# Causal attention: row maxima of twelve of sixteen query blocks ahead of the scores, four beside them, and the diagonal mask added by VectorE

## Chip, cores and metric

One core of a Trainium2 chip runs the whole program. The metric is the device time of one execution in microseconds; the lower the better.

## What is computed

Two layers of a small network over 2 x 2048 tokens of width 256. The change lies in the causal attention of the first layer alone: 16 query heads of width 16 share 4 key and value heads.

```python
att = jnp.einsum('bsgmd,btgd->bgmst', q, k) / scale
causal = jnp.triu(jnp.ones((s, s), bool), 1)
att = jnp.where(causal, -jnp.inf, att)
att = jax.nn.softmax(att, axis=-1)
ctx = jnp.einsum('bgmst,btgd->bsgmd', att, v).reshape(b, s, DIM)
...
x = _layernorm(x + _L0_attn_ref(x, wq, wk, wv, wo), axis=-1)
x = _layernorm(x + _L0_ffn_ref(x, wr, br, w1, b1, w2, b2), axis=-1)     # mixture of experts
x = _layernorm(x + _L1_attn_ref(x, W_in, conv_w, conv_b, ...), axis=-1)  # state-space layer
x = _layernorm(x + _L1_ffn_ref(x, W1, b1, W2, b2), axis=-1)
```

## The kernel before

Attention works on 8 jobs (2 batches x 4 key heads, each with 4 query heads of 2048 rows), and each job has two halves. The maxima half multiplies each of 16 blocks of 128 query rows with its keys on TensorE into one of two banks of `mx_ps`, adds the diagonal mask by one more product, and lets VectorE reduce each bank to row maxima; at its end the maxima are turned by TensorE, split into three bfloat16 rows and sent through DRAM into three extra rows of `qa`. The scores half multiplies keys with queries and those extra rows, so that the maximum is already subtracted, ScalarE takes the exponential, GpSimd zeroes the future of diagonal blocks, and TensorE multiplies with the values; a job's last quarter (quad) is its last 512 query rows. The queues run one job apart: a first run has the maxima of job 0 alone, interleaved with the projections of the second batch; seven mixed runs have the scores of job n and the maxima of job n+1; a last run has the scores of job 7 alone. `schedule` and `only_max` give every engine the same order of units, and a job's scores wait for its extra rows. Attention ends before the next phase begins.

Of the kernel before, what the change touches and what calls it, by code (L numbers as in the profile page):

```python
# [9 lines left out]
ALU = mybir.AluOpType  # L10
# [3 lines left out]
P = 128  # L14
# [3 lines left out]
SEG = 512  # L18
# [38 lines left out]
INVERSE_STEP = (13, 22, 31, 6)  # L57
# [8 lines left out]
def attention_phase(nc, xT, wq, wkv, qk_parts, v_rows, shift_rows, ctx_rows, den_rows, inv_rows, ident_f, ident_b, tri_st, consts, consts_in, zero, later):  # L66
# [8 lines left out]
    for i in range(SBLK):  # L75
        T = (i + 1) * P
        if T <= SEG:
            m_units += [(i, (m, m + 1), 0, T) for m in (0, 2)]
        else:
            for m in range(GS):  # L80
                m_units += [(i, (m,), t, min(1024, T - t)) for t in range(0, T, 1024)]
    NM = len(m_units) + 1
# [8 lines left out]
    schedule, m_cost, e_cost, mi, turn_at = [], 0, 0, 0, None  # L91
    m_total = sum(len(h) * k + 120 for _, h, _, k in m_units)
    e_total = sum(GS * (SEG - cols(q, t) + 150) for q, t in steps)
    for e in range(NE):
        q, t = steps[e // GS]
        e_cost += SEG - cols(q, t) + 150
        schedule.append(("scores", e))
        if mi < len(m_units) and m_cost / m_total < M_LEAD * e_cost / e_total:
            m_cost += len(m_units[mi][1]) * m_units[mi][3] + 120
            schedule.append(("max", mi))  # L100
            mi += 1
        if mi == len(m_units) and turn_at is None:
            turn_at = len(schedule) + 6

        if e % GS == 3 and e > GS:
            schedule.append(("values", e // GS - 1))
            if steps[e // GS - 1][1] == (steps[e // GS - 1][0] + 1) * SB_PER_QUAD - 1:
                schedule.append(("norm", steps[e // GS - 1][0]))
        if e % GS == 2 and e // GS in INVERSE_STEP[:QUADS - 1]:
            schedule.append(("inverse", INVERSE_STEP.index(e // GS)))  # L110
    schedule += [("values", NSTEP - 1), ("norm", QUADS - 1)]
    inverse_at = schedule.index(("scores", INVERSE_STEP[QUADS - 1] * GS))
    schedule.insert(turn_at, ("turn", 0))
    only_max, pieces = [], [("qk", c) for c in range(3)] + [("v", a) for a in range(4)]
    parts = [(kind, x, n) for n in range(AHEAD, 2 * AHEAD) for kind, x in pieces]
    for u in range(len(m_units)):
        only_max.append(("max", u))
        if u % 3 != 2 and parts:
            only_max.append(parts.pop(0))
        for n in range(AHEAD, 2 * AHEAD):  # L120
            if u == ((n - AHEAD) * len(pieces) + 3) * 3 // 2 + 4:
                only_max.append(("rest", n))
    only_max.append(("turn", 0))

    with ExitStack() as ctx:
# [6 lines left out]
        mx = s.sb("mx", [P, GS, SBLK, 2])  # L132
# [32 lines left out]
        mx_filled, mx_read = s.sem("mx_filled"), s.sem("mx_read")  # L165
# [21 lines left out]
        def order(jm, je):  # L187
            if je is None:
                return only_max
            return [x for x in schedule if jm is not None or x[0] not in ("max", "turn")]  # L190

        with nc.Block() as block:
            @block.sync
            def _(sp):
                def load(j, u):
                    b_, g_ = j // GROUPS, j % GROUPS
                    tok = b_ * SEQ
                    for r, (qp, kp) in enumerate(QK_PAIRS):
                        sp.dma_start(qa[u][r * HD:(r + 1) * HD],
                                     qk_parts[qp, bass.ds(g_ * GS * HD, GS * HD), bass.ds(tok, SEQ)]  # L200
                                     .rearrange("(m d) n -> d m n", d=HD)).then_inc(loaded[u], 16)
                        sp.dma_start(ka[u][r * HD:(r + 1) * HD],
                                     qk_parts[kp, bass.ds(D + g_ * HD, HD), bass.ds(tok, SEQ)]
                                     ).then_inc(loaded[u], 16)
                    sp.dma_start(va[u][:, :, 0:HD],
                                 v_rows[bass.ds(tok, SEQ), bass.ds(g_ * HD, HD)]
                                 .rearrange("(a p) d -> p a d", p=P)).then_inc(loaded[u], 16)

                def shift(j, u):
                    sp.wait_ge(sh_done, j + 1)  # L210
                    sp.dma_start(shift_rows.rearrange("k a p -> a k p"), sh[:]).then_inc(sh_out, 16)
                    sp.wait_ge(sh_out, 16 * j + 16)
                    sp.dma_start(qa[u][KROWS:SROWS], shift_rows.rearrange("k (m i) p -> k m (i p)", m=GS)
                                 ).then_inc(sh_in[u], 16)
# [65 lines left out]
                def run(jm, je, um, ue):  # L280
                    if je:
                        spread_inverses(je - 1, QUADS - 1)
                        store(je - 1, QUADS - 1)
                    if je is not None:
                        for q in range(QUADS - 1):
                            spread_inverses(je, q)
                            store(je, q)
                            if q == 0 and je and je - 1 + NB < NG:
                                load(je - 1 + NB, (ue - 1) % NB)
                    if jm is not None:  # L290
                        shift(jm, um)
# [10 lines left out]
            def _(pe):  # L302
                def masked(ps, at, tri, stop=True):
                    return pe.matmul(ps[:, at:at + P], ident_b[:], tri[:], start=False, stop=stop)  # L304

                def max_unit(j, u, n):
                    i, heads, t0, T = m_units[n]
                    if n == 0:
                        pe.wait_ge(mx_read, j * NM + 1)
                    elif n >= 2:  # L310
                        pe.wait_ge(mx_read, j * NM + n)
                    for x, m in enumerate(heads):
                        for c in range(0, T, SEG):
                            w = min(SEG, T - c)
                            ps = mx_ps[:, n % 2, x * SEG + c:x * SEG + c + w]
                            diagonal = t0 + c + w == (i + 1) * P
                            mm = pe.matmul(ps, qa[u][0:KROWS, m, i * P:(i + 1) * P], ka[u][0:KROWS, t0 + c:t0 + c + w],  # L317
                                           start=True, stop=not diagonal)
                            if diagonal:
                                mm = masked(ps, w - P, tri_st)  # L320
                    mm.then_inc(mx_filled, 1)

                def turn_max(j):
                    pe.wait_ge(row_max, j + 1)
                    pe.wait_ge(mx_read, j * NM + NM - 1)
                    pe.transpose(mx_ps[:, 0, 0:P], mrow[:], ident_f[:]).then_inc(mx_filled, 1)
# [25 lines left out]
                def run(jm, je, um, ue):  # L352
                    if jm is not None:
                        pe.wait_ge(loaded[um], LOADS * (jm // NB + 1) if isinstance(jm, int) else LOADS * ((jm + 0) // NB + 1))
                    if je is not None:
                        pe.wait_ge(sh_in[ue], 16 * (je // NB + 1))
                    for kind, n, *x in order(jm, je):
                        if kind == "max":
                            max_unit(jm, um, n)
# [4 lines left out]
                        elif kind == "turn":  # L364
                            turn_max(jm)
                        elif kind == "scores":
                            scores(je, ue, n)
                        elif kind == "values":
                            values(je, ue, n)
# [121 lines left out]
            def _(dve):  # L491
# [14 lines left out]
                def max_unit(j, n):  # L506
                    i, heads, t0, T = m_units[n]
                    dve.wait_ge(mx_filled, j * NM + n + 1)
                    if len(heads) == 2:
                        src = mx_ps[:, n % 2].rearrange("p (h n) -> p h n", n=SEG)[:, :, 0:T]  # L510
                    else:
                        src = mx_ps[:, n % 2:n % 2 + 1, 0:T]
                    dve.tensor_reduce(mx[:, heads[0]:heads[-1] + 1, i, int(t0 > 0)], src, AX.X, ALU.max).then_inc(mx_read, 1)  # L513

                def shift(j):

                    dve.wait_ge(mx_read, j * NM + NM)
                    dve.tensor_reduce(mrow[:, 0:GS * SBLK], mx[:].rearrange("p m i c -> p (m i) c"), AX.X, ALU.max).then_inc(row_max, 1)
                    dve.wait_ge(mx_filled, j * NM + NM)
                    if j:  # L520
                        dve.wait_ge(sh_out, 16 * j)
                    t = mx_ps[0:GS * SBLK, 0, 0:P]
                    dve.tensor_scalar(sh[:, 0], t, -1.0, None, ALU.mult).then_inc(sh_hi, 1)
                    dve.wait_ge(sh_hi, j + 1)
                    dve.scalar_tensor_tensor(sh_rest[:], t, -1.0, sh[:, 0], ALU.mult, ALU.subtract).then_inc(mx_read, 1)
                    dve.wait_ge(mx_read, j * NM + NM + 1)
                    dve.tensor_copy(sh[:, 1], sh_rest[:]).then_inc(sh_mid, 1)
                    dve.wait_ge(sh_mid, j + 1)
                    dve.tensor_tensor(sh[:, 2], sh_rest[:], sh[:, 1], ALU.subtract).then_inc(sh_done, 1)
# [12 lines left out]
                def run(jm, je):  # L542
                    for at, (kind, n, *x) in enumerate(order(jm, je)):
                        if je and at == inverse_at:
                            inverse(je - 1, QUADS - 1)
                        if kind == "max":
                            max_unit(jm, n)
                        elif kind == "turn":
                            shift(jm)
# [1655 lines left out]
```

## Time and profile before

| | |
|---|---|
| median of 3 runs | 2866.05 us (2859.22 to 2870.51) |
| profiled execution, its own time | 2864.46 us |
| span of its trace | 2862.7 us |
| busy over the span | TensorE (PE) 77%, VectorE (DVE) 67%, ScalarE (ACT) 52%, GpSimd (POOL) 39% |
| maxima reductions (line 513) | 704, 661.4 us busy in all |
| first and last of them start at | 67.5 and 979.1 us |

The rows below are in microseconds from the start of the span, unless marked ns. Busy time of an engine is that of its instructions; products overlap in TensorE's pipe, so the durations of single products add up to more than the time that passes. "Idle before" is the time in which the engine stood still ahead of an instruction, with what released it.

### The profile page before, as it was taken

Reading aid. Unit: us, or ns where it says so; the run is one execution under the profiler, and the core shown is the slowest. Engines: PE = TensorE matmul, PEld = TensorE weight load, DVE = VectorE, ACT = ScalarE, POOL = GpSimd, SP = SyncE. Lnnn points to the kernel's source line nnn. Section 1 sums busy time; section 2 is a strip of 40 time slices with the busy share of each in tenths; the row PEclk is TensorE's granted clock in tenths of the full one; section 3 lists DMA queues with packets and bytes.
Section 4 is the critical chain, followed back from the end, with each engine's and each line's share of the span. In section 5 each row is a group of like instructions: output and inputs, shape, how many; then the busy total and the mean of one; then the engine's idle time right before and its main releaser. Section 6 shows DMA issues by size and latency. Waiting matters only on the chain. (4 is left out here: it accounts for less than half of the span.)

```text
span 2862.7 us, 35563 instructions
## 1 busy us (share of the span) xinstructions
PE 2202.1 (77%) x10298; PEld 977.4 (34%) x10299; DVE 1932.3 (67%) x2231; ACT 1500.8 (52%) x2619; POOL 1108.7 (39%) x971
## 2 busy tenths in 40 slices
PE   4679999999999985349999345577777878777676
PEld 2323333333333214336666121123232323232334
DVE  2678778687787603412222478999989898989981
ACT  2116766666666782012222247576766666676441
POOL 1101111101111110120000348989788888878640
PEclk7859999999999997679999667678787879797778
DMA  7840033032130005721110672424261525243410
GB/s 155 145 195 9 15 40 42 12 42 38 15 41 15 13 14 187 251 71 31 32 33 29 206 219 59 110 60 126 44 155 44 141 53 132 72 112 82 104 35 15
DMA packets 178368, 228.63 MB, mean 80 GB/s; under 512 B 51991, under 2 KB 110583, under 8 KB 177924
## 3 DMA queue, kind: packets, MB, share of 16 engines
q1 hardware_dynamic: 167306, 200.68, 29.7%
q10 hardware_dynamic: 7826, 17.61, 1.7%
q0 software_dynamic: 3072, 8.39, 0.9%
q8 instruction: 74, 1.21, 0.2%
q14 instruction: 90, 0.74, 0.1%
HBM read 162.53 MB, written 63.95 MB: 79 GB/s over the span
## 5 line engine op out<-in xcount | busy, mean ns | idle before, releaser
L513 DVE TENSOR_REDUCE att_mx<-att_mx_ps 128x1 f32<-128x1024 f32 (+5 forms) x704 | 661.4, 977 | 246.3 <-PE att_mx_ps L304 166.0
L440 ACT ACTIVATE att_prob<-att_st_ps 128x512 f32<-128x512 f32 (+3 forms) x1280 | 600.5, 537 | 319.5 <-PE att_st_ps L334 309.6
L2016 POOL TENSOR_TENSOR ssm_h<-ssm_du_s,ssm_b_sb 128x512 f32<-128x512 f32 x512 | 637.0, 1273 | 187.4 <-DVE ssm_hc L1902 136.0
L1846 DVE TENSOR_TENSOR_SCAN ssm_h<-ssm_decay,ssm_carry,ssm_h 128x512 f32<-128x512 f32 x448 | 549.7, 1270 | 52.6 <-POOL ssm_h L2016 36.5
L1717 ACT ACTIVATE ssm_decay<-ssm_delta_s,ssm_a_neg 128x512 f32<-128x512 f32 x512 | 350.7, 687 | 307.5 <-DVE ssm_h L1846 303.0
L317 PE MATMUL att_mx_ps<-att_ka,att_qa 96*128 96x512 bf16 (+3 forms) x1280 | 371.5, 365 | 80.2 <-DVE att_mx L513 48.6
L334 PE MATMUL att_st_ps<-att_qa,att_ka 99*128 99x512 bf16 (+3 forms) x1280 | 380.6, 353 | 32.9 <-ACT att_prob L440 19.5
L347 PE MATMUL att_acc_ps<-att_prob,att_va 128*32 128x512 f32 (+3 forms) x2560 | 300.8, 542 | 4.1 <-POOL att_prob L466 4.0
L1902 DVE TENSOR_TENSOR ssm_hc<-ssm_h,ssm_c_ps 128x2048 f32<-128x2048 f32 x128 | 290.0, 2265 | 2.1 <-PE ssm_y_ps L1594 1.2
L466 POOL TENSOR_SCALAR_AFFINE_SELECT att_prob<-att_prob 128x512 f32<-128x512 f32 x128 | 81.3, 635 | 480.2 <-ACT att_prob L440 480.2
L334 PEld LDWEIGHTS att_st_ps<-att_qa,att_ka 99*128 99x128 bf16 x1280 | 108.6, 97 | 345.2 <-ACT att_prob L440 242.8
L1620 PE MATMUL ssm_f_ps<-ssm_xT,ssmw_w_in 128*128 128x512 f32 x256 | 160.9, 762 | 85.0 <-ACT ssm_sz L1764 47.0
L317 PEld LDWEIGHTS att_mx_ps<-att_ka,att_qa 96*128 96x128 bf16 x1280 | 112.9, 100 | 215.3 <-DVE att_mx L513 121.9
L1594 PE MATMUL ssm_y_ps<-ssm_hc,ssmw_adds 128*32 128x512 f32 x1024 | 170.4, 744 | 14.7 <-DVE ssm_yt L1916 14.7
L470 POOL TENSOR_TENSOR att_post<-att_post 128x512 f32<-128x512 f32 x32 | 40.6, 1269 | 348.5 <-DMA att_post<-inv_rows 340.0
L1586 PE MATMUL ssm_c_ps<-ssm_bc,ssmw_sel 96*128 96x512 bf16 x128 | 59.1, 462 | 135.4 <-DVE ssm_hc L1902 135.3
L976 DVE TENSOR_TENSOR moe_hb<-moe_h_ps,moe_b 128x1024 f32<-128x1024 f32 x39 | 47.8, 1225 | 168.1 <-PE moe_h_ps L900 168.1
L1699 PE MATMUL ssm_fy_ps<-ffnw_w,ssm_hid 128*128 128x256 f32 x512 | 151.0, 449 | 8.4 <-ACT ssm_hid L1827 8.4
L1690 PE MATMUL ssm_g_ps<-ssm_x3T,ffnw_w 128*128 128x512 f32 x256 | 141.4, 681 | 17.9 <-ACT ssm_hid L1827 13.3
L918 PE MATMUL moe_y_ps<-moe_w,moe_hT 128*128 x624 | 144.1, 384 | 3.1 <-issue 1.9
L900 PE MATMUL moe_h_ps<-moe_w,moe_xT 128*128 x312 | 142.3, 599 | 0.6 <-ACT moe_xT L945 0.6
L1094 POOL DMA_INDIRECT comb_y<-done_rows,all_pos x8 | 7.8, 977 | 343.7 <-POOLq L35 341.6
(224 smaller groups left out, 2696.4 us busy)
## 6 DMA issues: line engine op xcount, KB each, us to landing
ssm_delta_s<-delta_rows SPq DMA_DIRECT2D x128, 256.0 KB, 4.5
ssm_du_s<-du_rows SPq DMA_DIRECT2D x128, 256.0 KB, 6.6
att_qa<-qk_parts SPq DMA_DIRECT2D x48, 256.0 KB, 10.0
moe_w<-in_ew ACTq DMA_DIRECT2D x1, 8192.0 KB, 23.3
moe_w<-in_ew SPq DMA_DIRECT2D x1, 8192.0 KB, 41.8
ssm_b_sb<-b_rows SPq DMA_DIRECT2D x128, 64.0 KB, 3.5
delta_rows<-ssm_delta SPq DMA_DIRECT2D x8, 1024.0 KB, 4.4
du_rows<-ssm_du SPq DMA_DIRECT2D x32, 256.0 KB, 5.0
```

Of the source, the lines that this page charges most:

```text
L317: mm = pe.matmul(ps, qa[u][0:KROWS, m, i * P:(i + 1) * P], ka[u][0:KROWS, t0 + c:t0 + c + w], start=True, stop=not diagonal)
L334: pe.matmul(ps, ka[u][0:SROWS, t * P:(t + 1) * P], qa[u][0:SROWS, m, q * SEG + c0:(q + 1) * SEG], start=True, stop=True).then_inc(st_fille ...
L347: mm = pe.matmul(acc_ps[32 * m:32 * m + 32, c0:SEG], va[u][:, t, :], prob[:, (n * GS + m) % PRING, c0:SEG], start=(t == 0), stop=(t == (q ...
L440: act.activation(prob[:, e % PRING, c0:SEG], st_ps[:, e % 3, c0:SEG], ACT.Exp, scale=HD ** -0.5).then_inc(exp_done, 1)
L513: dve.tensor_reduce(mx[:, heads[0]:heads[-1] + 1, i, int(t0 > 0)], src, AX.X, ALU.max).then_inc(mx_read, 1)
L1594: mm = pe.matmul(y_ps[j * NJ:(j + 1) * NJ], adds[:], hc[:, j], start=(g == 0), stop=(g == GROUP_S - 1))
L1620: mm = pe.matmul(f_ps[:], w_in[:, k, col:col + P], xT[:, k], start=(k == 0), stop=(k == KD - 1))
L1699: mm = pe.matmul(fy_ps[:, a // 2, (a % 2) * D:(a % 2 + 1) * D], hid[:, c % 2, a * P:(a + 1) * P], f_w2[:, c], start=False, stop=(c == FK - ...
L1717: act.activation(decay[:, k % DRING], delta_s[:, c % 2, j], ACT.Exp, scale=a_neg[:, k:k + 1]).then_inc(decay_done, 1)
L1846: dve.tensor_tensor_scan(h[:, k % RING], decay[:, k % DRING], h[:, k % RING], 0.0 if first else carry[:, k:k + 1], ALU.mult, ALU.add).then ...
L1902: dve.tensor_tensor(hc[:], h[:, r:r + JS], c_ps[:].unsqueeze(1).broadcast_to([P, JS, SEG]), ALU.mult).then_inc(hc_done, 1)
L2016: pool.tensor_tensor(h[:, k % RING], du_s[:, c % 2, j], b_sb[:, g], ALU.mult).then_inc(drive_done, 1)
```

## The change

The mask of the diagonal block is no longer added by a product: the four heads' diagonal blocks become one unit of 4 x 128 columns, which VectorE adds to the mask into SBUF and then reduces from there, and the other units lose the diagonal's columns. A job has 96 units in place of 88. The units of query blocks 0 to 11 (`ahead`) stay one job ahead; those of blocks 12 to 15 (`behind`) move into the job's own scores run, ahead of the next job's units, so that the first run lacks them and the last run has them. The maxima are turned and sent in two parts, and the scores of the last quad wait for the second part. The loads for a later job are cut into three pieces around it.

```diff
@@ -54,7 +54,10 @@
 SROWS = KROWS + 3
 PRING = 8
 M_LEAD = 1.1
-INVERSE_STEP = (13, 22, 31, 6)
+TURN_LAG = 6
+SPLIT = 3 * SB_PER_QUAD
+PARTS = (range(0, SPLIT), range(SPLIT, SBLK))
+INVERSE_STEP = (13, 24, 31, 6)
...
@@ -73,13 +76,13 @@
 
     m_units = []
     for i in range(SBLK):
-        T = (i + 1) * P
-        if T <= SEG:
+        T = i * P
+        if 0 < T <= SEG:
             m_units += [(i, (m, m + 1), 0, T) for m in (0, 2)]
-        else:
+        elif T:
             for m in range(GS):
                 m_units += [(i, (m,), t, min(1024, T - t)) for t in range(0, T, 1024)]
-    NM = len(m_units) + 1
+        m_units.append((i, tuple(range(GS)), T, P))
     steps = [(q, t) for q in range(QUADS) for t in range((q + 1) * SB_PER_QUAD)]
     NSTEP = len(steps)
     NE = NSTEP * GS
...
+    ahead = [u for u, (i, *_) in enumerate(m_units) if i in PARTS[0]]
+    behind = [u for u, (i, *_) in enumerate(m_units) if i in PARTS[1]]
+    NM, FIRST = len(m_units) + 2, len(ahead) + 1
...
+    m_order = behind + ahead
...
         e_cost += SEG - cols(q, t) + 150
         schedule.append(("scores", e))
-        if mi < len(m_units) and m_cost / m_total < M_LEAD * e_cost / e_total:
-            m_cost += len(m_units[mi][1]) * m_units[mi][3] + 120
-            schedule.append(("max", mi))
+        if mi < len(m_order) and m_cost / m_total < M_LEAD * e_cost / e_total:
+            _, heads, _, T = m_units[m_order[mi]]
+            m_cost += len(heads) * T + 120
+            schedule.append(("max", m_order[mi]))
             mi += 1
-        if mi == len(m_units) and turn_at is None:
-            turn_at = len(schedule) + 6
+            for part, last in ((1, behind[-1]), (0, ahead[-1])):
+                if schedule[-1] == ("max", last):
+                    turns[part] = len(schedule)
...
     schedule += [("values", NSTEP - 1), ("norm", QUADS - 1)]
-    inverse_at = schedule.index(("scores", INVERSE_STEP[QUADS - 1] * GS))
-    schedule.insert(turn_at, ("turn", 0))
+    for part in sorted(turns):
+        schedule.insert(turns[part] + TURN_LAG, ("turn", part))
     only_max, pieces = [], [("qk", c) for c in range(3)] + [("v", a) for a in range(4)]
     parts = [(kind, x, n) for n in range(AHEAD, 2 * AHEAD) for kind, x in pieces]
-    for u in range(len(m_units)):
+    for u in ahead:
         only_max.append(("max", u))
-        if u % 3 != 2 and parts:
+        if u % 2 and parts:
             only_max.append(parts.pop(0))
         for n in range(AHEAD, 2 * AHEAD):
-            if u == ((n - AHEAD) * len(pieces) + 3) * 3 // 2 + 4:
+            if u == (n - AHEAD) * 2 * len(pieces) + 9:
                 only_max.append(("rest", n))
+    assert not parts
     only_max.append(("turn", 0))
...
-        mx = s.sb("mx", [P, GS, SBLK, 2])
+        mx = s.sb("mx", [P, GS, SBLK, 3])
+        masked = s.sb("masked", [P, 2, GS, P])
...
         def order(jm, je):
             if je is None:
                 return only_max
-            return [x for x in schedule if jm is not None or x[0] not in ("max", "turn")]
+            return [x for x in schedule if jm is not None or x not in late]
+
+        late = [("max", u) for u in ahead] + [("turn", 0)]
+
+        def slots(jm, je):
+            numbered, n = [], 0
+            for kind, x, *more in order(jm, je):
+                numbered.append((kind, x, n, *more))
+                n += kind in ("max", "turn")
+            return numbered
+
+        def slot(je, n):
+            return n if je is None else je * NM + FIRST + n
...
+            return n % 2 if je is None else (FIRST + n) % 2
 
         with nc.Block() as block:
             @block.sync
...
+                def shift(j, u, part):
+                    n = 2 * j + part
+                    rows = slice(0, GS * SPLIT) if part == 0 else slice(GS * SPLIT, GS * SBLK)
+                    cells = slice(PARTS[part][0] * P, (PARTS[part][-1] + 1) * P)
+                    sp.wait_ge(sh_done, n + 1)
+                    sp.dma_start(shift_rows[:, rows].rearrange("k a p -> a k p"), sh[0:GS * len(PARTS[part])]).then_inc(sh_out, 16)
+                    sp.wait_ge(sh_out, 16 * n + 16)
+                    sp.dma_start(qa[u][KROWS:SROWS, :, cells], shift_rows[:, rows].rearrange("k (m i) p -> k m (i p)", m=GS)
                                  ).then_inc(sh_in[u], 16)
...
+                        fetch(je, ue, range(2), False)
                     if je is not None:
                         for q in range(QUADS - 1):
                             spread_inverses(je, q)
                             store(je, q)
-                            if q == 0 and je and je - 1 + NB < NG:
-                                load(je - 1 + NB, (ue - 1) % NB)
+                            if q == 0:
+                                fetch(je, ue, range(2, 4), False)
+                                shift(je, ue, 1)
+                                fetch(je, ue, range(4, 6), True)
                     if jm is not None:
-                        shift(jm, um)
+                        shift(jm, um, 0)
...
-                def masked(ps, at, tri, stop=True):
-                    return pe.matmul(ps[:, at:at + P], ident_b[:], tri[:], start=False, stop=stop)
-
-                def max_unit(j, u, n):
-                    i, heads, t0, T = m_units[n]
-                    if n == 0:
-                        pe.wait_ge(mx_read, j * NM + 1)
-                    elif n >= 2:
-                        pe.wait_ge(mx_read, j * NM + n)
-                    for x, m in enumerate(heads):
+                def max_unit(je, u, x, n):
+                    i, heads, t0, T = m_units[x]
+                    if je is not None or n >= 2:
+                        pe.wait_ge(mx_read, slot(je, n))
+                    for y, m in enumerate(heads):
+                        at = y * (P if len(heads) == GS else SEG)
                         for c in range(0, T, SEG):
                             w = min(SEG, T - c)
-                            ps = mx_ps[:, n % 2, x * SEG + c:x * SEG + c + w]
-                            diagonal = t0 + c + w == (i + 1) * P
-                            mm = pe.matmul(ps, qa[u][0:KROWS, m, i * P:(i + 1) * P], ka[u][0:KROWS, t0 + c:t0 + c + w],
-                                           start=True, stop=not diagonal)
-                            if diagonal:
-                                mm = masked(ps, w - P, tri_st)
+                            mm = pe.matmul(mx_ps[:, bank(je, n), at + c:at + c + w], qa[u][0:KROWS, m, i * P:(i + 1) * P],
+                                           ka[u][0:KROWS, t0 + c:t0 + c + w], start=True, stop=True)
...
                     mm.then_inc(mx_filled, 1)
 
-                def turn_max(j):
-                    pe.wait_ge(row_max, j + 1)
-                    pe.wait_ge(mx_read, j * NM + NM - 1)
-                    pe.transpose(mx_ps[:, 0, 0:P], mrow[:], ident_f[:]).then_inc(mx_filled, 1)
+                def turn_max(je, part, n):
+                    pe.wait_ge(row_max, 1 if je is None else je * 2 + 3 - part)
+                    pe.wait_ge(mx_read, slot(je, n))
+                    pe.transpose(mx_ps[:, bank(je, n), 0:P], mrow[:], ident_f[:]).then_inc(mx_filled, 1)
 
                 def scores(j, u, e):
                     q, t = steps[e // GS]
...
+                    for kind, n, at, *x in slots(jm, je):
                         if kind == "max":
-                            max_unit(jm, um, n)
+                            max_unit(je, um if n in ahead else ue, n, at)
                         elif kind == "qk":
                             piece_qk(x[0], n)
                         elif kind == "v":
                             piece_v(x[0], n)
                         elif kind == "turn":
-                            turn_max(jm)
+                            turn_max(je, n, at)
                         elif kind == "scores":
+                            if n == steps.index((QUADS - 1, 0)) * GS:
+                                pe.wait_ge(sh_in[ue], 32 * (je // NB) + 32)
                             scores(je, ue, n)
...
-                def max_unit(j, n):
-                    i, heads, t0, T = m_units[n]
-                    dve.wait_ge(mx_filled, j * NM + n + 1)
+                def max_unit(je, x, n):
+                    i, heads, t0, T = m_units[x]
+                    dve.wait_ge(mx_filled, slot(je, n) + 1)
+                    ps = mx_ps[:, bank(je, n):bank(je, n) + 1]
+                    if len(heads) == GS:
+                        dve.tensor_tensor(masked[:, i % 2], ps[:, 0, 0:GS * P].rearrange("p (h n) -> p h n", n=P),
+                                          tri_st[:].unsqueeze(1).broadcast_to([P, GS, P]), ALU.add).then_inc(mx_read, 1)
+                        dve.wait_ge(mx_read, slot(je, n) + 2)
+                        dve.tensor_reduce(mx[:, :, i, 2], masked[:, i % 2], AX.X, ALU.max).then_inc(diagonals, 1)
+                        return
                     if len(heads) == 2:
-                        src = mx_ps[:, n % 2].rearrange("p (h n) -> p h n", n=SEG)[:, :, 0:T]
+                        src = ps.rearrange("p o (h n) -> p (o h) n", n=SEG)[:, :, 0:T]
                     else:
-                        src = mx_ps[:, n % 2:n % 2 + 1, 0:T]
+                        src = ps[:, :, 0:T]
                     dve.tensor_reduce(mx[:, heads[0]:heads[-1] + 1, i, int(t0 > 0)], src, AX.X, ALU.max).then_inc(mx_read, 1)
 
-                def shift(j):
-
-                    dve.wait_ge(mx_read, j * NM + NM)
-                    dve.tensor_reduce(mrow[:, 0:GS * SBLK], mx[:].rearrange("p m i c -> p (m i) c"), AX.X, ALU.max).then_inc(row_max, 1)
-                    dve.wait_ge(mx_filled, j * NM + NM)
-                    if j:
-                        dve.wait_ge(sh_out, 16 * j)
-                    t = mx_ps[0:GS * SBLK, 0, 0:P]
-                    dve.tensor_scalar(sh[:, 0], t, -1.0, None, ALU.mult).then_inc(sh_hi, 1)
-                    dve.wait_ge(sh_hi, j + 1)
-                    dve.scalar_tensor_tensor(sh_rest[:], t, -1.0, sh[:, 0], ALU.mult, ALU.subtract).then_inc(mx_read, 1)
-                    dve.wait_ge(mx_read, j * NM + NM + 1)
-                    dve.tensor_copy(sh[:, 1], sh_rest[:]).then_inc(sh_mid, 1)
-                    dve.wait_ge(sh_mid, j + 1)
-                    dve.tensor_tensor(sh[:, 2], sh_rest[:], sh[:, 1], ALU.subtract).then_inc(sh_done, 1)
+                def shift(je, part, n):
+                    k, w = (0 if je is None else je * 2 + 2 - part), len(PARTS[part])
+                    dve.wait_ge(mx_read, slot(je, n) + 1)
+                    dve.wait_ge(diagonals, (k + part) // 2 * SBLK + (SPLIT if part == 0 else 0))
+                    dve.tensor_reduce(mrow[:, 0:GS * w].rearrange("p (m i) -> p m i", i=w), mx[:, :, PARTS[part][0]:PARTS[part][-1] + 1],
+                                      AX.X, ALU.max).then_inc(row_max, 1)
+                    dve.wait_ge(mx_filled, slot(je, n) + 1)
+                    if k:
+                        dve.wait_ge(sh_out, 16 * k)
+                    t = mx_ps[0:GS * w, bank(je, n), 0:P]
+                    rows = slice(0, GS * w)
+                    dve.tensor_scalar(sh[rows, 0], t, -1.0, None, ALU.mult).then_inc(sh_hi, 1)
+                    dve.wait_ge(sh_hi, k + 1)
+                    dve.scalar_tensor_tensor(sh_rest[rows], t, -1.0, sh[rows, 0], ALU.mult, ALU.subtract).then_inc(mx_read, 1)
+                    dve.wait_ge(mx_read, slot(je, n) + 2)
+                    dve.tensor_copy(sh[rows, 1], sh_rest[rows]).then_inc(sh_mid, 1)
+                    dve.wait_ge(sh_mid, k + 1)
+                    dve.tensor_tensor(sh[rows, 2], sh_rest[rows], sh[rows, 1], ALU.subtract).then_inc(sh_done, 1)
 
                 for n in range(AHEAD):
                     residue(n)
```

## Rows read from the trace of the kernel before

**Rows 1.** Timeline of VectorE between 130 and 200 us, the end of the first run.

```profile
136.38 2.15 DVE L513 TENSOR_REDUCE att_mx<-att_mx_ps 128x1 f32<-128x384 f32 x3
...
172.14 19.15 DVE L513 TENSOR_REDUCE att_mx<-att_mx_ps 128x1 f32<-128x1024 f32 x16 [0.27 <-PE att_mx_ps L317]
...
199.95 0.43 DVE L513 TENSOR_REDUCE att_mx<-att_mx_ps 128x2 f32<-128x256 f32 x1 [6.61 <-PE att_mx_ps L304]
```

**Rows 2.** Groups by line and shape, TensorE and VectorE, 200 to 900 us, mixed runs.

```profile
L317 PE MATMUL att_mx_ps<-att_ka,att_qa 96*128 96x512 bf16 x691 | 222.7, 381 | 26.8 <-DVE att_mx L513 25.9
L317 PE MATMUL att_mx_ps<-att_ka,att_qa 96*128 96x384 bf16 x104 | 32.6, 327 | 0.3
...
L513 DVE TENSOR_REDUCE att_mx<-att_mx_ps 128x1 f32<-128x512 f32 x24 | 16.5, 686 | 7.0 <-PE att_mx_ps L304 7.0
```

**Rows 3.** Busy time by stretch: a mixed stretch, a stretch of the last run.

```profile
400.00:600.00 200.00, 186.03 (x1232) 66.25 (x1232) 145.76 (x171) 134.78 (x287) 26.65 (x35) 0.98 0.23 31
...
1020.00:1040.00 20.00, 17.43 (x101) 3.97 (x105) 0.25 (x1) 16.92 (x34) 0.64 (x1) 1.00 0.06 12
```

The columns of rows 3 are: stretch, its length, busy time (and instructions) of PE, of its weight loads, of DVE, ACT and POOL, TensorE's granted clock as a share of full speed, the DMA engines' mean busy share, GB/s.

More of the change, by code:

```diff
@@ L88, in cols @@
         return max(0, t - q * SB_PER_QUAD) * P
-    schedule, m_cost, e_cost, mi, turn_at = [], 0, 0, 0, None
+    ahead = [u for u, (i, *_) in enumerate(m_units) if i in PARTS[0]]
+    behind = [u for u, (i, *_) in enumerate(m_units) if i in PARTS[1]]
+    NM, FIRST = len(m_units) + 2, len(ahead) + 1
+    steps = [(q, t) for q in range(QUADS) for t in range((q + 1) * SB_PER_QUAD)]
+    NSTEP = len(steps)
+    NE = NSTEP * GS
+    def cols(q, t):
+        return max(0, t - q * SB_PER_QUAD) * P
+    schedule, m_cost, e_cost, mi, turns = [], 0, 0, 0, {}
+    m_order = behind + ahead
     m_total = sum(len(h) * k + 120 for _, h, _, k in m_units)
@@ L164, in attention_phase @@
         loaded = [s.sem(f"loaded{j}") for j in range(NB)]
-        mx_filled, mx_read = s.sem("mx_filled"), s.sem("mx_read")
+        mx_filled, mx_read, diagonals = s.sem("mx_filled"), s.sem("mx_read"), s.sem("diagonals")
         row_max, sh_hi, sh_res, sh_mid, sh_done = (s.sem(n) for n in ("row_max", "sh_hi", "sh_res", "sh_mid", "sh_done"))
@@ L189, in order, with bank @@
                 return only_max
-            return [x for x in schedule if jm is not None or x[0] not in ("max", "turn")]
+            return [x for x in schedule if jm is not None or x not in late]
[8 more added lines that the diff above has]
+            return n if je is None else je * NM + FIRST + n
+        def bank(je, n):
+            return n % 2 if je is None else (FIRST + n) % 2
         with nc.Block() as block:
@@ L194, in _, with fetch, load @@
             def _(sp):
-                def load(j, u):
+                def fetch(je, ue, pairs, with_v):
+                    if je and je - 1 + NB < NG:
+                        load(je - 1 + NB, (ue - 1) % NB, pairs, with_v)
+                def load(j, u, pairs=range(len(QK_PAIRS)), with_v=True):
                     b_, g_ = j // GROUPS, j % GROUPS
                     tok = b_ * SEQ
-                    for r, (qp, kp) in enumerate(QK_PAIRS):
+                    for r in pairs:
+                        qp, kp = QK_PAIRS[r]
                         sp.dma_start(qa[u][r * HD:(r + 1) * HD],
@@ L204, in load @@
                                      ).then_inc(loaded[u], 16)
[L205 to L213, printed above, removed]
+                    if with_v:
+                        sp.dma_start(va[u][:, :, 0:HD],
+                                     v_rows[bass.ds(tok, SEQ), bass.ds(g_ * HD, HD)]
+                                     .rearrange("(a p) d -> p a d", p=P)).then_inc(loaded[u], 16)
+                def shift(j, u, part):
[6 more added lines that the diff above has]
+                    sp.dma_start(qa[u][KROWS:SROWS, :, cells], shift_rows[:, rows].rearrange("k (m i) p -> k m (i p)", m=GS)
                                  ).then_inc(sh_in[u], 16)
@@ L355, in run @@
                     if je is not None:
-                        pe.wait_ge(sh_in[ue], 16 * (je // NB + 1))
-                    for kind, n, *x in order(jm, je):
+                        pe.wait_ge(sh_in[ue], 32 * (je // NB) + 16)
+                    for kind, n, at, *x in slots(jm, je):
                         if kind == "max":
-                            max_unit(jm, um, n)
+                            max_unit(je, um if n in ahead else ue, n, at)
                         elif kind == "qk":
@@ L542, in run @@
                 def run(jm, je):
-                    for at, (kind, n, *x) in enumerate(order(jm, je)):
-                        if je and at == inverse_at:
+                    for kind, n, at, *x in slots(jm, je):
+                        if je and (kind, n) == ("scores", INVERSE_STEP[QUADS - 1] * GS):
                             inverse(je - 1, QUADS - 1)
                         if kind == "max":
-                            max_unit(jm, n)
+                            max_unit(je, n, at)
                         elif kind == "turn":
-                            shift(jm)
+                            shift(je, n, at)
                         elif kind == "rest":
```

## Prediction

> Attention ends before the next phase begins, so what it saves comes off the end. Its first run is bound by the maxima: VectorE is the slow side of the two-bank exchange, and from 136 us on it reduces little but blocks 12 to 15, 16 of 19 us back to back near the end; the first unit of the mixed runs starts at 199.95 us [rows 1]. The change takes those blocks out of the first run: about 55 us. Against that stand 12 diagonal units, each an add and a reduction of 512 columns, about 2 x 0.69 us by the nearest row [rows 2], less the columns that the other units lose: some 12 us more of VectorE, part of it in waits, and the projections now stretch to the run's end. I count 36 us saved.
>
> The mixed runs, some 111 us a job (67.5 and 979.1 us are the first and last reductions, seven jobs from 200 on), are bound by TensorE, busy 186 of 200 us, with VectorE at 146 [rows 3]. Dropping 128 columns from 64 products is worth about 54 ns each (381 against 327) [rows 2], and 16 products go: about 4 us a job. VectorE gains 16 x 1.37 us less 12 us, some 10 us a job, and comes to about 85% of the run, closer in the stretches with maxima. TensorE will wait more for its two banks, above all at the diagonal units and the small blocks. I leave 1 us a job, 6 us in all.
>
> The last run takes about 90 us, 21 less than a mixed one; with 42% of a job's maxima it grows by 9 us. The second part's rows should arrive before the last quad. Sum: -36 - 6 + 9 = -33 us.
>
> The strongest way to slower: VectorE at its limit costs each mixed run 8 us, and the shift rows queue behind the large weight load so that the first run gives back only 25 us, which with 9 us for the last run ends at about 2906 us.
>
> I predict 2833 us, 8 times in 10 between 2797 and 2864; faster by over 0.5% 0.72, within 0.5% 0.15, slower 0.13.

## The result, and the profile after

The changed kernel takes 2877.96 us (median of 11 runs, 2875.62 to 2880.8) against 2867.94 us before (median of 11): the ratio is 1.0049, with a 95% interval of 1.0039 to 1.0059. It is slower by half a per cent. The profiled executions have spans of 2876.7 and 2862.7 us.

The attention phase holds 11.6 of the 14.0 us by which these spans differ. Every job has 160 exponentials, so the first exponential of a job marks its start in the trace; the phase is taken to end with ScalarE's last copy of the accumulators.

| us in the profiled executions | before | changed | difference |
|---|---|---|---|
| first exponential (end of the first run) | 199.5 | 173.2 | -26.3 |
| seven mixed runs | 790.9 | 823.7 | +32.8 (113.0 to 117.7 a job) |
| last run | 92.6 | 97.7 | +5.1 |
| end of attention | 1083.0 | 1094.6 | +11.6 |

What follows attention, which nobody edited, takes 1779.7 us before and 1782.1 us changed. It lies between 1777.5 and 1788.8 us in all the profiles of this study, so small differences are read from the attention phase and not from the whole time.

First the end of the first run in the changed kernel, as [rows 1] have it for before: the timelines of VectorE (three lines) and of ScalarE (two lines).

```profile
145.69 0.69 DVE L553 TENSOR_REDUCE att_mx<-att_masked 128x4 f32<-128x512 f32 x1
...
159.01 1.82 DVE L559 TENSOR_REDUCE att_mx<-att_mx_ps 128x1 f32<-128x1024 f32 x2 [10.48 <-PE att_mx_ps L356]
...
175.34 0.69 DVE L559 TENSOR_REDUCE att_mx<-att_mx_ps 128x1 f32<-128x512 f32 x1 [12.75 <-PE att_mx_ps L356]
...
150.08 22.86 ACTq L472 DMA_DIRECT2D sorted_rows<-all_zero  x10
173.23 3.30 ACT L479 ACTIVATE att_prob<-att_st_ps 128x512 f32<-128x512 f32 x7 [30.05 <-issue]
```

The last maxima of the first run end near 146 us, where before they ran to 191 us: 45 us earlier. The mixed runs begin at 159 and stop again: ScalarE is busy until 173 issuing ten transfers that zero a buffer of a later phase, and its first exponential stands behind them in its queue. Before, it issued the same ten from 145.1 to 167.4 us, while nothing waited for it.

The first product of the scores waits for job 0's extra rows, before (first line) and changed (second):

```profile
198.89 0.60 PE L334 MATMUL att_st_ps<-att_qa,att_ka 99*128 99x512 bf16 x1 [6.74 <-DMA att_qa<-shift_rows]
157.52 0.60 PE L371 MATMUL att_st_ps<-att_qa,att_ka 99*128 99x512 bf16 x1 [10.20 <-DMA att_qa<-shift_rows]
```

These rows took 3.5 us longer in the changed kernel. The product's result then stood for some 15 us until ScalarE was free.

The groups of the mixed runs, which answer to [rows 2] (TensorE from 300 to 900 us, VectorE from 173.2 to 996.9 us):

```profile
L356 PE MATMUL att_mx_ps<-att_ka,att_qa 96*128 96x512 bf16 x493 | 161.5, 386 | 28.5 <-DVE att_mx L559 27.6
L356 PE MATMUL att_mx_ps<-att_ka,att_qa 96*128 96x128 bf16 x408 | 49.3, 223 | 8.2 <-DVE att_mx L559 6.4 <-DVE att_sh_rest L574 1.8
L356 PE MATMUL att_mx_ps<-att_ka,att_qa 96*128 96x384 bf16 x80 | 25.2, 336 | 0.2
...
L553 DVE TENSOR_REDUCE att_mx<-att_masked 128x4 f32<-128x512 f32 x112 | 77.0, 688 | 3.9
L550 DVE TENSOR_TENSOR att_masked<-att_mx_ps,all_tri_st 128x512 f32<-128x512 f32 x112 | 76.4, 682 | 10.5 <-PE att_mx_ps L356 10.5
```

A diagonal unit costs VectorE 0.682 us for the add and 0.688 us for the reduction, as the estimate of twice 0.69 had it.

Busy time by stretch, the columns of [rows 3]: the seven mixed runs and the last run, first before and then changed.

```profile
199.50:990.40 790.90, 744.54 (x4937) 263.12 (x4935) 592.31 (x678) 540.13 (x1148) 105.40 (x139) 0.99 0.19 25
990.40:1083.00 92.60, 77.61 (x478) 18.60 (x477) 1.01 (x4) 74.36 (x165) 15.16 (x20) 0.98 0.06 13
```

```profile
173.20:996.90 823.70, 746.01 (x4826) 244.50 (x4827) 669.80 (x878) 542.68 (x1149) 105.50 (x139) 0.97 0.18 30
996.90:1094.60 97.70, 86.63 (x555) 24.28 (x553) 39.35 (x49) 75.59 (x165) 15.22 (x20) 1.00 0.06 13
```

In the mixed runs VectorE has 77.5 us more to do (11.1 a job). TensorE's busy time is the same, so its idle time grew from 46.4 to 77.7 us: 31.3 of the 32.8 us. TensorE's mean clock isn't quite the same (0.99 and 0.97). The last mixed run, the scores of job 6, ran at full clock in both, first before and then changed:

```profile
878.40:990.40 112.00, 106.03 (x703) 36.71 (x701) 84.68 (x97) 76.61 (x165) 15.25 (x20) 1.00 0.06 12
```

```profile
880.90:996.90 116.00, 104.70 (x693) 34.14 (x691) 96.06 (x126) 77.11 (x166) 15.26 (x20) 1.00 0.05 12
```

There the run grew by 4.0 us: TensorE is busy 1.3 us less and idle 5.3 us more.

The view of waits over the seven mixed runs says on whom TensorE's products waited, first before, then changed (total, times, longest):

```profile
PE att_mx_ps L317 <- DVE att_mx L513: 29.3, 67, 1.7
```

```profile
PE att_mx_ps L356 <- DVE att_mx L559: 48.4, 115, 1.4
...
PE att_mx_ps L363 <- DVE att_mrow L565: 8.5, 7, 1.2
...
PE att_mx_ps L356 <- DVE att_sh_rest L574: 2.5, 7, 0.4
```

29.3 us of waits for VectorE became 59.4. The first line of each view is the wait for a bank of `mx_ps`, 29.3 and 48.4 us; the other two belong to the second turn of the maxima, which now stands in the middle of every job: 1.2 and 0.4 us each, 11.0 in all.

### The profile page after: what moved, and what is told of

The parts are those of the page before. It is cut to its first block and busy times, and to the rows that moved or that the text cites. A ratio compares the mean times of both kernels' runs of the same rounds, so it can differ in the third digit from the quotient of the medians.

```text
span 2876.7 us, 35670 instructions
## 1 busy us (share of the span) xinstructions
PE 2179.7 (76%) x10178; PEld 957.8 (33%) x10179; DVE 2024.0 (70%) x2463; ACT 1503.8 (52%) x2619; POOL 1109.0 (39%) x971
## 5 line engine op out<-in xcount | busy, mean ns | idle before, releaser
L559 DVE TENSOR_REDUCE att_mx<-att_mx_ps 128x1 f32<-128x1024 f32 (+11 forms) x640 | 586.1, 950 | 169.2 <-PE att_mx_ps L356 165.1
L356 PE MATMUL att_mx_ps<-att_ka,att_qa 96*128 96x128 bf16 (+3 forms) x1664 | 376.0, 317 | 99.9 <-DVE att_mx L559 65.2
L371 PE MATMUL att_st_ps<-att_qa,att_ka 99*128 99x512 bf16 (+3 forms) x1280 | 396.5, 356 | 43.1 <-ACT att_prob L479 26.1
L356 PEld LDWEIGHTS att_mx_ps<-att_ka,att_qa 96*128 96x128 bf16 x1664 | 136.7, 100 | 248.3 <-DVE att_mx L559 137.9
```

Source lines behind the costliest of these rows:

```text
L356: mm = pe.matmul(mx_ps[:, bank(je, n), at + c:at + c + w], qa[u][0:KROWS, m, i * P:(i + 1) * P], ka[u][0:KROWS, t0 + c:t0 + c + w], start= ...
L371: pe.matmul(ps, ka[u][0:SROWS, t * P:(t + 1) * P], qa[u][0:SROWS, m, q * SEG + c0:(q + 1) * SEG], start=True, stop=True).then_inc(st_fille ...
```

## Experiments

The theories: A, VectorE's added passes over the diagonal units stall TensorE's two banks; B, the new order (four blocks behind, small blocks late, a second turn) costs the mixed runs, whatever the mask. Later came C, uneven pairs of units make the exchange of banks serial, against D, VectorE's total work alone sets the waits. Apart from them: why the first run gave back only 26 us.

**The lead alone.** The old units and the mask as a product, in the new order.

```diff
-        T = i * P
-        if 0 < T <= SEG:
+        T = (i + 1) * P
+        if T <= SEG:
...
-        m_units.append((i, tuple(range(GS)), T, P))
...
+                            if diagonal:
+                                mm = pe.matmul(mx_ps[:, bank(je, n), at + c + w - P:at + c + w], ident_b[:], tri_st[:],
+                                               start=False, stop=True)
```

> The changed kernel with the diagonal mask back as a product on TensorE (88 units a job, no VectorE add), the four last blocks still in the job's own run. From the two traces: a mixed run is 113.0 us before and 117.7 us changed, the first exponential starts at 199.5 and 173.2 us, the last run takes 90.8 and 95.9 us. Theory A (VectorE's added passes over the diagonal units stall TensorE's two banks): mixed runs go back to about 113 us, first exponential stays near 173, last run near 96, so about 2868 - 26 + 5 = 2847 us. Rival B (the new order costs the mixed runs: large blocks first, small blocks late, a second turn): mixed runs stay at 117 us or more and the time near 2878 us.

Measured: 2861.05 us, ratio to before 0.999 (0.9976 to 1.0004). First exponential at 174.8 us, mixed runs of 115.3 us, last run 97.9 us, attention ends at 1079.6 us. This lies halfway: neither theory holds alone. Without the VectorE mask 2.4 of the 4.7 us a job are gone; 2.3 stay. In these mixed runs the waits read:

```profile
PE att_mx_ps L356 <- DVE att_mx L556: 34.8, 73, 0.8
...
PE att_mx_ps L366 <- DVE att_mrow L561: 5.7, 7, 0.8
```

So by its waits the second turn is 0.8 us a job. The rest shows in the last quad. In job 6, at full clock, the last quad before and then with the order alone (busy time by stretch, then TensorE's waits for a bank in the same stretch):

```profile
945.40:990.40 45.00, 42.73 (x271) 13.55 (x269) 30.83 (x34) 32.17 (x66) 5.21 (x7) 1.00 0.08 16
...
PE att_mx_ps L317 <- DVE att_mx L513: 0.5, 2, 0.3
```

```profile
932.60:981.70 49.10, 43.40 (x277) 13.90 (x276) 31.49 (x43) 32.53 (x67) 5.36 (x7) 1.00 0.06 14
...
PE att_mx_ps L356 <- DVE att_mx L556: 3.7, 7, 0.8
```

The quad grew by 4.1 us with almost the same work for VectorE. Before, its reductions there are of 1024 columns (18) and of 640 to 896 (10), of the last blocks; in the new order, where the last blocks come first, they are of 1024 (20) and of 128 to 512 (16).

**The mask alone.** The kernel before with diagonal units, added and reduced by VectorE.

```diff
+                    if len(heads) == GS:
+                        dve.tensor_tensor(masked[:, i % 2], mx_ps[:, n % 2, 0:GS * P].rearrange("p (h n) -> p h n", n=P),
+                                          tri_st[:].unsqueeze(1).broadcast_to([P, GS, P]), ALU.add).then_inc(mx_read, 1)
+                        dve.wait_ge(mx_read, j * NM + n + 2)
+                        dve.tensor_reduce(mx[:, :, i, 2], masked[:, i % 2], AX.X, ALU.max).then_inc(diagonals, 1)
+                        return
```

> The kernel before with only the mask changed: diagonal units, added and reduced by VectorE, all maxima one whole job ahead as before. Theory A: mixed runs of about 117 to 118 us (+33 us in seven), and the first run, bound by VectorE, some 12 us longer: about 2913 us. Rival B: mixed runs of 112 to 113 us, so about 2875 us with the longer first run.

Measured: 2934.67 us, ratio 1.0241 (1.0224 to 1.0258). First exponential at 207.4 us, mixed runs of 121.6 us. Theory A has the direction and put it too low: the mask by itself costs 8.6 us a job in the old order, where 4 to 5 were expected. TensorE's waits in the mixed runs, which were 29.3 us before:

```profile
PE att_mx_ps L315 <- DVE att_mx L515: 80.5, 133, 1.5
...
PE att_mx_ps L315 <- DVE att_masked L506: 2.4, 10, 0.2
```

**The changed kernel without the add.** The diagonal units are reduced straight from PSUM; the kernel leaves the mask out of the maxima.

```diff
-                        dve.tensor_tensor(masked[:, i % 2], ps[:, 0, 0:GS * P].rearrange("p (h n) -> p h n", n=P),
-                                          tri_st[:].unsqueeze(1).broadcast_to([P, GS, P]), ALU.add).then_inc(mx_read, 1)
-                        dve.wait_ge(mx_read, slot(je, n) + 2)
-                        dve.tensor_reduce(mx[:, :, i, 2], masked[:, i % 2], AX.X, ALU.max).then_inc(diagonals, 1)
+                        dve.tensor_reduce(mx[:, :, i, 2], ps[:, 0, 0:GS * P].rearrange("p (h n) -> p h n", n=P), AX.X, ALU.max
+                                          ).then_inc(mx_read, 1)
```

> The changed kernel without the add: the diagonal units are reduced straight from PSUM, so the maxima run over unmasked diagonal blocks (the softmax is then shifted by another bound, the future is zeroed later as before). It takes 16 adds of 0.68 us, 11 us of VectorE, from every job and leaves the order, the units and the products alone. Theory A: mixed runs fall by 4 to 6 us each, to about 112 to 113 us, the time to about 2840 us. Rival B: mixed runs stay near 117 us, the time near 2875 us.

Measured: 2846.37 us, ratio 0.9935 (0.9913 to 0.9956); mixed runs of 113.4 us, 4.2 less than in the changed kernel. Order, units and products are the changed kernel's, so this is the add and nothing else. The seven mixed runs:

```profile
171.20:965.30 794.10, 731.69 (x4826) 243.63 (x4827) 601.76 (x766) 540.10 (x1149) 105.32 (x139) 0.99 0.19 31
```

VectorE's busy time falls by 68.0 us and the seven runs by 29.6 us. TensorE is busy 14.3 us less with the same products, at a mean clock of 0.99 in place of 0.97, and idle 15.3 us less. Theory A holds for the step from the changed kernel.

The last mixed run at full clock, first with the order alone and then without the add:

```profile
866.40:981.70 115.30, 106.93 (x709) 36.81 (x707) 85.64 (x102) 77.07 (x166) 15.23 (x20) 1.00 0.06 12
```

```profile
852.30:965.30 113.00, 103.98 (x693) 34.30 (x691) 86.37 (x110) 76.74 (x166) 15.22 (x20) 1.00 0.05 12
```

Between these two kernels lie the diagonal units and the dropped products of the mask: TensorE is busy 3.0 us less and the run is 2.3 us shorter. The add then makes it 116.0 us, 3.0 more.

**The zeroing transfers later.** ScalarE issues them among job 6's exponentials.

```diff
-                for dst, src, done in later:
-                    act.dma_start(dst, src).then_inc(done, 16)
+                issue(later[:1])
...
                             if kind == "scores":
                                 exps(je, n)
+                                if isinstance(jm, int) and jm == NG - 1 and n % 16 == 15:
+                                    issue(later[1 + n // 16:2 + n // 16])
```

> The changed kernel with ScalarE's ten zeroing transfers moved from ahead of its first exponential into the scores of job 6, one after every 16 exponentials; the 8 MB weight load stays where it was. In the changed trace ScalarE issues the ten from 150.1 to 172.9 us, and the first exponential starts at 173.2 although its scores could start at 158. Theory (the issuing of these transfers on ScalarE's queue holds the first exponentials back): first exponential near 159 us, time about 2878 - 13 = 2865 us. Rival (the load on the DMA engines, not the queue, sets that start; the shift rows come later behind the weight load, or the late transfers cost job 6 as much): time stays within 3 us of 2878.

Measured: 2866.12 us, ratio 1.001 (0.9996 to 1.0024), beside 1.0049 for the changed kernel. First exponential at 159.0 us; mixed runs of 117.5 us as in the changed kernel; one transfer now takes 0.34 us to issue in job 6:

```profile
159.05 0.60 ACT L482 ACTIVATE att_prob<-att_st_ps 128x512 f32<-128x512 f32 x1 [14.84 <-PE att_st_ps L371]
...
883.92 0.35 ACTq L473 DMA_DIRECT2D sorted_rows<-all_zero  x1
893.53 0.34 ACTq L473 DMA_DIRECT2D sorted_rows<-all_zero  x1
```

The queue was the cause of the late start: in the changed kernel the first product of the scores ran at 157.5 us and its exponential at 173.2. The load on the DMA engines costs less: with the ten moved away this product still waits 10.1 us for the extra rows (`shift_rows` to `qa`), where it waited 6.7 before the change.

**Even units.** Rows of over 1024 columns are cut into two nearly equal units. What suggested it is this timeline of the run with the lead alone, in the last quad of job 3:

```profile
595.54 1.42 DVE L556 TENSOR_REDUCE att_mx<-att_mx_ps 128x1 f32<-128x1024 f32 x2 [0.81 <-PE att_mx_ps L356]
...
596.82 0.60 PE L356 MATMUL att_mx_ps<-att_ka,att_qa 96*128 96x512 bf16 x2 [0.77 <-DVE att_mx L556]
597.46 1.23 DVE L556 TENSOR_REDUCE att_mx<-att_mx_ps 128x1 f32<-128x1024 f32 x1 [0.50 <-PE att_mx_ps L356]
```

TensorE waits 0.77 us for a bank whose 1024 columns are being reduced, then VectorE waits 0.50 us for TensorE to fill it: the 128 columns in the other bank cover neither.

```diff
-                m_units += [(i, (m,), t, min(1024, T - t)) for t in range(0, T, 1024)]
+                half = T if T <= 1024 else (i + 1) // 2 * P
+                m_units += [(i, (m,), t, min(half, T - t)) for t in range(0, T, half)]
```

> The changed kernel with each long row of keys (over 1024 columns) cut into two nearly equal units (640 and 512, 640 and 640, ... 1024 and 896) in place of 1024 and the rest; as many units and columns, 12 more products a job (an estimate of 1 us a job by the rows). In the run with the lead alone changed, the last quad's products for a 1024-column unit waited 0.2 to 0.8 us for the reduction of the 1024 columns two units earlier, with only a unit of 128 to 512 columns between. Theory C (the uneven pairs make the two-bank exchange serial, and the new order puts them beside the last quad's scores): TensorE's waits for VectorE in the last quad of a mixed run fall from 4.5 to under 2 us, a mixed run from 117.7 to about 115 us, the time from 2878 to about 2860 us. Rival D (VectorE's total work sets the waits, however it is cut): waits and mixed runs within 1 us of the changed kernel's, the time 2873 to 2885 us.

Measured: 2861.31 us, ratio 0.9972 (0.9955 to 0.9989); mixed runs of 115.0 us, attention ends at 1077.4 us. TensorE's waits in the last quad of job 6, changed kernel (948.0 to 996.9 us) and then with even units (932.6 to 979.4 us):

```profile
PE att_mx_ps L356 <- DVE att_mx L559: 4.5, 9, 1.3
```

```profile
PE att_mx_ps L357 <- DVE att_mx L560: 1.4, 6, 0.3
```

Theory C holds: VectorE's work fell by no more than 4.3 us over the seven runs (669.8 to 665.5), and the runs by 19.0 us; job 6 at full clock takes 114.0 us in place of 116.0.

## Why the prediction was wrong

The prediction was 2833 us, faster with a chance of 0.72 and, 8 times in 10, no later than 2864 us; the kernel took 2877.96 us. Its sum had three terms: first run -36, seven mixed runs -6, last run +9. In the traces they are -26.3, +32.8 and +5.1 us. The main cause of the outcome is the middle term: TensorE, which sets the pace of the mixed runs, waits more for VectorE. Its waits on VectorE there went from 29.3 to 59.4 us (48.4 for a free bank of the maxima, 11.0 at the second turn), and the runs from 790.9 to 823.7 us. Three steps, each measured with a kernel that takes one of them, lead from 113.0 to 117.7 us a mixed run; the last mixed run had full clock in all four kernels:

| kernel | mean of seven mixed runs, us | step | last mixed run, us | step |
|---|---|---|---|---|
| before | 113.0 | | 112.0 | |
| new order, mask still a product | 115.3 | +2.3 | 115.3 | +3.3 |
| diagonal units in place of the mask's products, mask left out of the maxima | 113.4 | -1.8 | 113.0 | -2.3 |
| the change: VectorE adds the mask | 117.7 | +4.2 | 116.0 | +3.0 |

(The steps of the means are taken from the times of all seven runs.)

- **The step that failed: "TensorE will wait more for its two banks ... I leave 1 us a job".** The mechanism was named and priced at about 3 us of waits a job against 4 us of TensorE's time saved. In its place the table has 6.5 us for the order and the add, and 1.8 us saved: 4.7 us a job lost (6.3 and 2.3, so 4.0, at full clock). VectorE's load was forecast well (10 us more a job; measured 11.1, and it is busy 81% of the mixed runs where 85% was forecast). What was wrong was to judge by the share: an engine with 19% of its time free still stops TensorE whenever one bank takes longer to empty than TensorE needs for what stands between two fillings of it. Taking only the VectorE add away, with the order and all products left alone, made a mixed run 4.2 us shorter (117.7 to 113.4) and the kernel 0.9935 of the time before. The old order with only the mask moved to VectorE made a mixed run 8.6 us longer and the kernel 2.4% slower. The waits also lie elsewhere than forecast, which put them at the diagonal units and the small blocks: between 300 and 900 us, 28.5 us of TensorE's idle time stand before products of 512 columns and 8.2 us before those of 128.

- **What the mask on VectorE costs and gives.** It takes VectorE 1.37 us a unit, for 128 of the columns of each of four heads, which had ridden along in longer reductions for some 0.14 us a head (0.686 against 0.549 us for 512 and 384 columns). The Trainium skill, VectorE: DVE Perf Modes, section "The perf-mode tier table (the rule you actually need)", says that reductions, and sums of two tensors with an operand in PSUM, have only the 1x mode; the trace agrees, with 0.682 us for the add and 0.688 us for the reduction of as many columns. On TensorE the saving, which the prediction counted as 4 us a job, hardly appears over the seven runs: its busy time is 744.5 us before and 746.0 us after, with 111 fewer products in the trace. Where the clock is full it does appear, smaller: in the last mixed run, with the new order in both kernels, TensorE was busy 106.9 us with the mask as a product and 104.0 us with diagonal units and no add.

- **What the order costs.** With the order alone changed and the mask still a product, a mixed run takes 115.3 us, 2.3 more than before, and the kernel's time can't be told from the one before (0.999). The prediction had no term for that. It falls in the last quad: in job 6, at full clock, this took 45.0 us before and 49.1 us in the new order, and TensorE's waits for a bank in it rose from 0.5 to 3.7 us, with VectorE as busy as before (30.8 and 31.5 us). The new order puts long rows cut into 1024 columns and a rest of 128 to 512 there, where before the rest was 640 columns or more. With equal cuts in the changed kernel a mixed run takes 115.0 us in place of 117.7, and the waits of this quad fall from 4.5 to 1.4 us. Another part is the second turn: once a job TensorE waits 0.8 us there for the row maxima with the order alone, 1.2 us in the changed kernel. No run combined equal cuts with the add left out, so whether these gains add up is open.

- **The first run, -36 forecast, -26.3 measured.** The maxima ended 45 us earlier, so here the estimate was low. Some 4 us of it went with the extra rows on their way through DRAM, as the prediction feared: TensorE waited 10.2 us for them where it had waited 6.7. Another 14 us were lost behind ScalarE, which the prediction didn't see: its queue issued ten zeroing transfers from 150.1 to 172.9 us, and before, this time lay in the shadow of the maxima. With the ten moved to a later job, the first exponential came at 159.0 instead of 173.2 us, and the kernel took 2866.1 us, level with the time before (1.001).

- **The last run, +9 forecast, +5.1 measured.** Part of the four blocks' products fit into TensorE's free time beside the scores: it was busy 77.6 of 92.6 us before and is busy 86.6 of 97.7 us now. The second part's rows arrived before the last quad.

- **The way to slower that the prediction itself named** (VectorE costs each mixed run 8 us, and the first run gives back only 25 us) came nearest. It put 8 us a job where 4.7 were measured, without VectorE being at its limit, and its 25 us against 26.3 are partly luck: it blamed the extra rows alone, which cost 4 us, and most was lost in ScalarE's queue.

## What to carry to other kernels

Price work that moves to the other side of a two-buffer exchange unit by unit: what counts is whether each buffer is emptied within the time that the filling engine has other work, and a unit that costs the emptying engine two passes can stall the engine that sets the pace, even with a fifth of the emptier's time free. (No run tried a heavier weight for such units in the schedule.) Ask the same of a new order: which units now meet the stage that has the least room. Cut the units evenly, so that neither side waits for a long one behind a short one. And when a phase is shortened, look at what hid in its shadow: transfers issued by an engine that idled there can become the first thing that the next phase waits for.

## What the runs showed of the hardware

Issuing a transfer isn't always cheap for the engine that does it. ScalarE took 22.86 us for ten of 512 KB issued right behind one of 8 MB on its own queue, and 0.34 us for one of them later, alone; arithmetic behind them in its order waits. The Trainium skill, DMA: Bandwidth & Descriptors, section "Issuing engines are not separate DMA queues", calls the sequencer's time to start a transfer usually small against the transfer; the single issues agree (0.34 us beside a median of 2.7 us to landing), the ten behind the large one, at 2.3 us each, don't.

TensorE's clock took a share too. These are stretches of 2 us in the third quad of job 1 of the changed kernel (the columns of the busy-time view, the clock third from the end):

```profile
330.00:332.00 2.00, 1.91 (x16) 0.51 (x14) 1.93 (x4) 0.89 (x3) 0.40 (x1) 1.00 0.13 29
332.00:334.00 2.00, 0.66 (x4) 0.33 (x4) 1.44 (x5) 0.87 (x3) 0.00 (x0) 1.00 0.43 111
334.00:336.00 2.00, 1.59 (x11) 0.62 (x15) 1.90 (x6) 1.03 (x2) 0.00 (x0) 0.65 1.14 145
336.00:338.00 2.00, 2.00 (x10) 0.27 (x3) 0.91 (x2) 0.00 (x0) 0.00 (x0) 0.50 1.04 117
```

At the second turn (332 to 334 us) TensorE is busy 0.66 of 2 us, and then the granted clock falls to 0.50, the 1.2 GHz level. Not every second turn ends so: job 6 has one too and kept full clock. The whole third quad took 40.7 us at a mean clock of 0.87 in this job and 37.1 us at 1.00 in job 6, with the same work:

```profile
319.50:360.20 40.70, 37.70 (x229) 12.82 (x228) 34.28 (x48) 24.04 (x50) 3.79 (x6) 0.87 0.39 45
...
910.70:947.80 37.10, 33.64 (x229) 11.47 (x228) 34.07 (x48) 23.60 (x49) 3.83 (x6) 1.00 0.04 9
```

Over the seven mixed runs the mean clock is 0.97 in the changed kernel and 0.99 before, so a part of the 32.8 us is this. How large a part can be read from the last mixed run, which had full clock in both kernels: it grew by 4.0 us, from 112.0 to 116.0, where the mean of the seven grew by 4.7. So most of the loss is waiting at full clock, and an estimate from these two figures leaves some 0.7 us a job to the clock. No run held the clock in the other six.
